# Two gated attention and feed-forward layers: the quantised FFN weights arrive as twelve plain float32 pieces cast on GpSimd, with new orders on all five queues

## The chip, the cores and the metric

One Trainium2 chip, all 8 cores. Each core has 4 of the 32 batches and a full copy of the weights; no core talks to another. The metric is the device time of the slowest core in microseconds. The kernel before takes 200.16 us (median of 3 runs, 199.96 to 200.25).

## The reference, cut to what matters

```python
x = x + tanh(g_xattn[0]) * attention0(layernorm(x), ctx)        # softmax(xn @ ctx.T) @ ctx
x = x + tanh(g_ffn[0])   * routed_lora(layernorm(x), A, B, Wr, br)
x = x + tanh(g_xattn[1]) * attention1(layernorm(x), ctx, Wq, bq, Wk, bk)
x = x + tanh(g_ffn[1])   * quantised_ffn(layernorm(x), w_gate, w_up, w_down, ...)

# attention1: Q = xn @ Wq.T + bq; K = ctx @ Wk.T + bk; softmax(Q @ K.T / 32) @ ctx
# quantised_ffn: rows of bf16(xn) * inv_gate and bf16(xn) * inv_up are scaled to +-127 and rounded;
#   gate = codes_g @ w_gate.T * scales, up = codes_u @ w_up.T * scales
#   inter = clip(silu(gate) * up, -10, 10), quantised again, @ w_down.T * scales
```

x and ctx are (32, 128, 1024) float32. w_gate and w_up are (512, 1024), w_down is (1024, 512), all float32 arrays that hold whole numbers up to 127, so a bf16 copy of them is exact.

## The kernel before, in words

A core holds 4 batches b of 128 tokens, D = 1024. TensorE computes K for all 4 batches and folds Wq into it: 16 weight chunks of 128 columns make kT (chunks 0 to 7, 512 columns wide) and gT (chunks 8 to 23 by index, since the last eight weight chunks are used once for each pair of batches, 256 columns wide). Step `project.u` is one of 192 units: u // 8 is the chunk, u % 8 the block of its contraction; a unit is three matmuls (high x high, high x low, low x high), since every float32 operand is split in two fp32r parts.

For this split, each chunk passes through four queues: SyncE's DMA queue loads it into one of 3 rooms of `w_raw` (`load_chunk`, L315; from chunk 5 on it waits until VectorE has split the chunk three before), ScalarE writes the high part (`upper_weights`, L488, waits for the matmuls of the chunk two before), VectorE the low part (`lower_weights`, L852), and TensorE may begin the chunk (`project`, L650 to L656). There are two rooms for split parts.

Between the units of `project` stand the steps of attention 0, the LoRA layer and attention 1 of the four batches. For example `turn1` (transposes of the normalised x, L662), `scores0` (L682), `turn_probs0`, `pv0` (L694 to L696), `turn2`, `low` (L715), `turn_low`, `lora` (L729 to L731), `turn3`, `scores1` (L756 and, last, L757), `turn_probs1` (L762), `pv1`. The FFN steps (`turn_u`, `turn_g`, `gate`, `up`, `turn_inter`, `down`) come at the end. Each engine runs its own list from `SCHEDULE`, strictly in order; there is no planner at run time. A step that waits holds everything behind it in the list of that engine.

Steps that the change and the prediction touch:

- VectorE `halve.0` (L984) scales the row `s_wup` once its DMA has landed, `halve.1` (L987) the row `s_wdown`. In the list of before `halve.0` stands right ahead of `scores1.0` (the row maximum, L974).
- GpSimd computes the reciprocal roots of the layer norms (`var1` to `var4`, L399 to L408), splits ctx (`split_ctx`, L413), and issues three casting loads (`load_ffn`, L416: float32 in HBM, bf16 in SBUF): w_up into `wuT`, w_down into `wdT`, w_gate into `wgT`, which lies in the room of `ctx_raw`.
- SyncE's queue loads everything else. The five rows of scales (`load_row`, L358) go to `ctxT_raw`, which is free after `scores0.3`.
- ScalarE copies the high part of ctx (`upper_ctx`, L483) once the DMA of ctx has landed.

```python
            def halve(n):
                if n == 0:
                    v.wait_ge(row_loaded[3], 16)
                    nc.vector.tensor_scalar(swu_bc, swu_bc, 0.5, None, ALU.mult).then_inc(swu_halved, 1)
```

Of the kernel before, what the change touches and what calls it, by code (L numbers as in the profile page):

```python
# [29 lines left out]
project.47 scores0.2 turn2.1 project.48 low.1 project.49-53 turn_probs0.2 turn_low.1 project.54-55 lora.1 pv0.2  # L30
project.56 turn1.3 project.57-62 turn2.2 project.63 low.2 project.64-68 scores0.3 project.69-74 turn_low.2
project.75-87 lora.2 project.88-94 turn_probs0.3 project.95-98 pv0.3 project.99-117 turn2.3 project.118-119 low.3
project.120-126 turn_low.3 project.127-128 turn3.0 project.129-133 scores1.0 project.134-136 turn_probs1.0 turn3.1
lora.3 project.137-139 pv1.0 project.140-151 scores1.1 project.152-158 turn_probs1.1 project.159-166 pv1.1
project.167-175 turn3.2 project.176-191 turn_u.0 turn_g.0 scores1.2 gate.0 turn_probs1.2 turn3.3 pv1.2 scores1.3 up.0
turn_u.1 turn_probs1.3 turn_g.1 pv1.3 gate.1 turn_inter.0 down.0 up.1 turn_g.2 turn_u.2 gate.2 up.2 turn_g.3 turn_u.3
# [3 lines left out]
ctxT.0 first.0 ctxT.1 first.2 first.1 ctxT.2-3 first.3 ctxT.4-7 stats1.0 norm1.0 weights.2 bias.0 project.7 scores0.0  # L40
stats1.1 norm1.1 small.0 turn_probs0.0 weights.3 pv0.0 project.15 norm2.0 stats1.2 weights.4 scores0.1 project.23
low.0 route.0 project.31 weights.5 split_up.0 turn_probs0.1 norm1.2 turn_low.0 weights.6 lora.0 pv0.1 stats1.3 norm2.1
project.39 low.1 weights.7 scores0.2 route.1 project.47 turn_low.1 turn_probs0.2 norm1.3 lora.1 pv0.2 norm2.2
project.55 weights.8 norm3.0 low.2 weights.9 route.2 project.63 scores0.3 weights.10 turn_low.2 weights.11 lora.2
# [13 lines left out]
project.119 weights.16 low.3 turn_low.3 weights.17 turn3.0 project.127 scores1.0 weights.18 turn_probs1.0 turn3.1
project.135 mean3.3 mean4.0 project.143 weights.19-20 scores1.1 norm4.0 project.151 turn_probs1.1 project.159
weights.21-22 mean4.1 project.167 project.175 weights.23 norm4.1 turn3.2 project.183 scale_g.0 scale_u.0 project.191  # L60
turn_u.0 turn_g.0 scale_g.1 scores1.2 turn_probs1.2 turn3.3 gate.0 scale_u.1 mean4.2 scores1.3 turn_probs1.3 norm4.2
turn_u.1 turn_g.1 scale_i.0 mean4.3 turn_inter.0 norm4.3 scale_g.2 scale_u.2 turn_g.2 turn_u.2 gate.1 scale_g.3 gate.2
# [1033 lines left out]
```

## Time and profile before

| | |
|---|---|
| median of 3 runs | 200.16 us |
| the profiled execution | 198.42 us |
| its span on the slowest core (core 1) | 196.4 us |
| spans of the eight cores | 190.6 to 196.4 us |
| TensorE matmul busy on core 1 | 179.1 us, 91% |
| VectorE, ScalarE, GpSimd busy | 130.9, 110.9, 55.4 us |
| DMA | 27.76 MB moved; 28.62 MB read from HBM |

The span counts from the first to the last instruction of a core. Matmuls overlap, so TensorE's busy time is no measure of its speed; what counts in it is where it is not busy, and its granted clock.

### The profile page before, as it was taken

What the parts mean: (1) busy time and instruction counts of PE and PEld (TensorE: products, weight loads), DVE (VectorE), ACT (ScalarE), POOL (GpSimd) and SP (SyncE); (2) the same over time, 40 slices, a digit from 0 to 9 for tenths busy, and PEclk for the clock granted to TensorE, in tenths of its full rate; (3) what the DMA queues carried; (4) which work ended last, traced back from release to release, by engine and by line L of the source; (5) the groups of instructions that cost most, each with busy time, mean ns of one, the idle gap of its engine ahead of it and who ended that gap; (6) DMA issues with size and microseconds to landing.
All of it is one profiled execution on the core that took longest, in us unless ns stands there. A gap on an engine that the chain in (4) does not pass through costs nothing.

```text
span 196.4 us, 3057 instructions; the slowest of 8 cores (190.6 to 196.4 us)
## 1 busy us (share of the span) xinstructions
PE 179.1 (91%) x1172; PEld 150.7 (77%) x1172; DVE 130.9 (67%) x224; ACT 110.9 (56%) x194; POOL 55.4 (28%) x65
## 2 busy tenths in 40 slices
...
GB/s 128 258 330 330 205 279 288 264 256 168 72 58 3 107 0 0 157 167 254 214 134 121 154 204 201 259 206 170 229 2 5 0 0 0 2 81 29 0 107 213
DMA packets 12590, 27.76 MB, mean 141 GB/s; under 512 B 1696, under 2 KB 4768, under 8 KB 12576
## 3 DMA queue, kind: packets, MB, share of 16 engines
q1 hardware_dynamic: 9968, 24.43, 39.1%
q0 software_dynamic: 2608, 3.15, 11.8%
...
HBM read 28.62 MB, written 2.10 MB: 156 GB/s over the span
## 4 chain that ended last, share of the span: by engine, by line
PE 53%; SPq 13%; DMA 12%; DVE 12%; ACT 5%; issue 2%; POOL 1%; DVEq 0%; ACTq 0%
PE kg L656 9%; PE kg L650 9%; PE kg L653 9%; DMA ctxT_raw<-in_s_wup_dram 7%; SPq L339 5%; DMA ctx_raw<-in_ctx_dram 5%; PE double L798 4%; PE single L715 3%; DVE sm L990 3%; SPq L336 2%; DVE kT_room L998 2%; PE double L756 2%; PE single L682 2%; PE double L662 2%; PE double L694 2%
## 5 line engine op out<-in xcount | busy, mean ns | idle before, releaser
L650 PE MATMUL kg<-kT_parts,w_parts 128*128 128x256 f32 x128 | 37.5, 293 | 0.0
L656 PE MATMUL kg<-kT_parts,w_parts 128*128 128x256 f32 x128 | 36.5, 285 | 0.0
L653 PE MATMUL kg<-kT_parts,w_parts 128*128 128x256 f32 x128 | 36.4, 285 | 0.0
L852 DVE TENSOR_TENSOR w_parts<-w_raw,w_parts 128x1024 fp32r<-128x1024 f32 x22 | 26.8, 1220 | 10.1 <-ACT w_parts L488 10.0
L650 PE MATMUL kg<-ctxT_parts,w_parts 128*128 128x512 f32 x64 | 26.7, 417 | 1.3 <-ACT w_parts L466 1.3
L488 ACT ACTIVATE w_parts<-w_raw 128x1024 fp32r<-128x1024 f32 x22 | 23.2, 1054 | 4.7 <-PE kg L656 3.9
L653 PE MATMUL kg<-ctxT_parts,w_parts 128*128 128x512 f32 x64 | 25.2, 394 | 0.2 <-DVE ctxT_parts L858 0.2
L656 PE MATMUL kg<-ctxT_parts,w_parts 128*128 128x512 f32 x64 | 25.2, 394 | 0.0
L650 PEld LDWEIGHTS kg<-kT_parts,w_parts 128*128 128x128 f32 x128 | 24.9, 195 | 0.3
L653 PEld LDWEIGHTS kg<-kT_parts,w_parts 128*128 128x128 f32 x128 | 24.8, 194 | 0.3
L656 PEld LDWEIGHTS kg<-kT_parts,w_parts 128*128 128x128 f32 x128 | 24.7, 193 | 0.0
L399 POOL TENSOR_SCALAR var_eps<-sq_sum 128x1 f32<-128x1 f32 x12 | 3.1, 261 | 74.9 <-ACT deviations L550 74.8
L401 POOL TENSOR_TENSOR rstd<-var_eps,minus_half 128x1 f32<-128x1 f32 x16 | 10.0, 630 | 21.5 <-DVE var_eps L902 20.5
L907 DVE TENSOR_SCALAR xn<-xs,neg_mean,rstd 128x1024 f32<-128x1024 f32 x12 | 10.6, 881 | 7.4 <-POOL rstd L401 6.9
L650 PEld LDWEIGHTS kg<-ctxT_parts,w_parts 128*128 128x128 f32 x64 | 12.1, 188 | 4.2 <-ACT w_parts L466 1.7
L413 POOL TENSOR_TENSOR ctx_parts<-ctx_raw,ctx_parts 128x1024 fp32r<-128x1024 f32 x4 | 9.5, 2383 | 19.4 <-ACT ctx_parts L483 19.4
L656 PEld LDWEIGHTS kg<-ctxT_parts,w_parts 128*128 128x128 f32 x64 | 12.0, 188 | 2.9 <-DVE w_parts L847 0.4
L653 PEld LDWEIGHTS kg<-ctxT_parts,w_parts 128*128 128x128 f32 x64 | 12.1, 189 | 2.6 <-DVE ctxT_parts L858 0.8
L550 ACT ACTIVATE deviations<-xs,neg_mean 128x1024 bf16<-128x1024 f32 x12 | 13.8, 1151 | 0.4
L510 ACT ACTIVATE xT<-double 128x512 f32<-128x512 f32 x16 | 8.7, 593 | 8.3 <-PE double L662 8.3
L503 ACT ACTIVATE gT<-kg 128x256 f32<-128x256 f32 x16 | 6.1, 382 | 8.2 <-PE kg L656 7.9
L499 ACT ACTIVATE kT_parts<-kg,bk_col 128x512 fp32r<-128x512 f32 x8 | 5.5, 688 | 6.9 <-PE kg L656 6.8
...
## 6 DMA issues: line engine op xcount, KB each, us to landing
...
```

Source lines behind the costliest of these rows:

```text
L339: sp.dma_start(xs[:, b, :], x[b]).then_inc(x_loaded[b], 16)
L401: ins = nc.gpsimd.tensor_tensor(rstd[:, b, n:n + 1], var_eps[:, b, n:n + 1], minus_half[:, :], ALU.pow)
L413: nc.gpsimd.tensor_tensor(ctx_parts[b][:, 1, :], ctx_raw[:, b % 2, :], ctx_parts[b][:, 0, :].bitcast(F32), ALU.subtract).then_inc(ctx_lo_d ...
L488: nc.scalar.activation(w_hi[:, i % 2, :, :].rearrange("p k m -> p (k m)"), w_raw[:, i % RAW, :], ACT.Copy).then_inc(w_hi_done.sem, 1)
L510: nc.scalar.activation(xT[:, b % 2, 4 * h:4 * h + 4, :].rearrange("p k t -> p (k t)"), banks(b, h), ACT.Copy).then_inc(copied[name].sem, 1)
L550: nc.scalar.activation(deviations[:, :], xs[:, b, :], ACT.Square, bias=neg_mean[:, b, n:n + 1], accum_out=sq_sum[:, b, n:n + 1]).then_inc( ...
L650: nc.tensor.matmul(bank, w_hi[:, i % 2, k, :], of_hi, start=(k == 0), stop=False)
L653: nc.tensor.matmul(bank, w_hi[:, i % 2, k, :], of_lo, start=False, stop=False)
L656: ins = nc.tensor.matmul(bank, w_lo[:, i % 2, k, :], of_hi, start=False, stop=(k == KD - 1))
L798: ins = nc.tensor.matmul(ffn_bank[b][h], qT[:, k, :], w[:, k, :], start=(k == 0), stop=(k == KD - 1))
L852: nc.vector.tensor_tensor(w_lo[:, i % 2, :, :].rearrange("p k m -> p (k m)"), w_raw[:, i % RAW, :], w_hi[:, i % 2, :, :].rearrange("p k m ...
L907: nc.vector.tensor_scalar(dst, xs[:, b, :], neg_mean[:, b, n:n + 1], rstd[:, b, n:n + 1], ALU.add, ALU.mult).then_inc(ready.sem, 1)
```

## The change

The three casting loads of GpSimd's queue go. Twelve plain float32 loads on SyncE's queue (`piece.0` to `piece.11`, 512 KB each) take their place: eight pass through the two rooms of `ctx_raw` (w_up, then w_down), four go to the four quarters of `ctxT_raw` (w_gate). GpSimd casts each with a `tensor_copy` of 128x1024 into the bf16 arrays. `ROW_ROOM` makes the rows of scales wait for the cast that frees their place. All five orders are new.

```diff
     "tensor": """
-project.0-1 project.8-9 warm.0 project.2 project.10 project.3 warm.1 project.11 project.4-7 project.12-15 turn1.0
-scores0.0 project.16-17 turn_probs0.0 project.18-22 pv0.0 turn1.1 project.23 scores0.1 project.24-27 turn2.0
-project.28 low.0 project.29-30 turn_probs0.1 project.31-38 turn_low.0 project.39-42 lora.0 pv0.1 project.43-46 turn1.2
...
+warm.0 project.0-1 warm.1 project.8-9 project.2 project.10 project.3 project.11 turn1.0 project.4-7 scores0.0
+project.12-14 turn1.1 project.15 scores0.1 project.16-17 turn_probs0.0 project.18-19 pv0.0 project.20-24 turn_probs0.1
+project.25-27 turn2.0 project.28-31 low.0 project.32-37 turn_low.0 project.38-39 lora.0 project.40 pv0.1 turn1.2
...
+lora.2 project.88-94 pv0.3 project.95-111 turn2.3 project.112-114 low.3
+project.115-123 turn_low.3 project.124-129 turn3.0 project.130-137 lora.3 scores1.0 project.138-140 turn_probs1.0
...
     "vector": """
-weights.12 turn_probs0.3 weights.13 pv0.3 weights.14 norm2.3 weights.15 norm3.1 low.3 weights.16 route.3 turn_low.3
-weights.17 halve.0 scores1.0 norm3.2 weights.18 turn_probs1.0 lora.3 pv1.0 weights.19 scores1.1 weights.20 norm3.3
-codes.0 turn_probs1.1 weights.21 pv1.1 weights.22 scales.0 weights.23 codes.1 scales.1 scores1.2 turn_probs1.2 gate.0
-pv1.2 scores1.3 halve.1 silu.0 turn_probs1.3 scale_i.0 pv1.3 codes.2 gate.1 scales.2 down.0 codes.3 scales.3 gate.2
...
+weights.11 turn_probs0.3 lora.2 weights.12 pv0.3 weights.13 norm2.3 weights.14 norm3.1 weights.15 low.3 route.3
+weights.16 turn_low.3 weights.17 norm3.2 lora.3 scores1.0 weights.18 turn_probs1.0 pv1.0 norm3.3 weights.19-20
+scores1.1 halve.0 weights.21 turn_probs1.1 codes.0 pv1.1 weights.22 scales.0 weights.23 halve.1 codes.1 scales.1
+scores1.2 turn_probs1.2 gate.0 pv1.2 silu.0 scores1.3 turn_probs1.3 scale_i.0 pv1.3 codes.2 scales.2 down.0 gate.1
...
     "scalar": """
-small.0 turn_probs0.0 weights.3 turn1.1 mean2.0 weights.4 ctx.1 turn2.0 scores0.1 project.23 split_up.0 low.0
-project.31 turn_probs0.1 weights.5 project.39 turn_low.0 weights.6 mean3.0 mean2.1 turn1.2 project.47 turn2.1
...
+ctx.0 scores0.0 turn_probs0.0 weights.3 scores0.1 split_up.0 mean2.0 ctx.1 turn_probs0.1 project.23 turn2.0
+weights.4-5 project.31 ctx.2 low.0 ctx.3 turn_low.0 weights.6 mean3.0 project.39 mean2.1 turn1.2 turn2.1 project.47
...
     "gpsimd": """
-var1.0 ctx.0 var1.1 var2.0 var1.2 ctx.1 var2.1 var1.3 ctx.2 var3.0-1 var2.2 ctx.3 var3.2 var2.3 load_ffn.0 load_ffn.2
-load_ffn.1 var3.3 var4.0 codes.0 var4.1 codes.1 gate.0 var4.2 silu.0 codes.2 var4.3 gate.1 codes.3 down.0 gate.2
+var1.0-1 ctx.0 var1.2 var2.0 ctx.1 var1.3 ctx.2-3 var2.1 var3.0 var2.2 cast.0 var3.1 cast.1-5 var3.2 cast.6 var2.3
+cast.7-11 var3.3 var4.0 codes.0 var4.1 codes.1 gate.0 var4.2 silu.0 codes.2 var4.3 codes.3 gate.1 down.0 gate.2
 silu.1-2 gate.3 silu.3 down.1-2
     "sync": """
-ctxT.0 first.0 ctxT.1 first.2 first.1 ctxT.2-3 first.3 ctxT.4-7 x.0 bias.0 w.2 ctx.0 x.1 ii.0 small.0 w.3 up.0 w.4
-down.0 x.2 ctx.1 x.3 w.5-7 ctx.2-3 w.8-12 row.0 w.13 row.1 w.14-15 row.2 w.16-18 row.3 w.19-20 row.4 w.21-23 store.0-7
+first.0 ctxT.0-1 first.2 ctxT.2 x.0 ctxT.3 first.1 ctxT.4-7 x.1 first.3 small.0 bias.0 w.2 ctx.0 x.2 w.3 ctx.1 up.0
+x.3 w.4 down.0 w.5 ii.0 ctx.2-3 w.6-8 piece.0 w.9-10 piece.1-2 w.11 piece.3-4 w.12 piece.5 w.13 piece.6 w.14-15
+piece.7-8 w.16-17 piece.9-11 row.0 w.18 row.1-2 w.19-21 row.3 w.22-23 row.4 store.0-7
...
+        ffn_piece = w_up_pieces + w_down_pieces + w_gate_pieces
+        ffn_piece_dst = wu_dst + wd_dst + wg_dst
+        ffn_piece_room = [ctx_raw[:, n % 2, :] for n in range(8)] + [late[:, n * D:(n + 1) * D] for n in range(4)]
...
+            ROW_ROOM = [0, 1, 3, 3]
+
+            def load_piece(n):
+                if n < 2:
+                    sp.wait_ge(ctx_lo_done.sem, ctx_lo_done.at(NB - 1))
+                elif n < 6:
+                    sp.wait_ge(wu_cast.sem, wu_cast.at(n - 2))
+                elif n < 8:
+                    sp.wait_ge(wd_cast.sem, wd_cast.at(n - 6))
+                elif n == 8:
+                    sp.wait_ge(scores[0].sem, scores[0].at(NB - 1))
...
+                sp.dma_start(room, ffn_piece[n]).then_inc(piece_loaded[n], 16)
+
             def load_row(n):
-                if n == 0:
-
-                    sp.wait_ge(scores[0].sem, scores[0].at(NB - 1))
+                if n < 4:
+                    sp.wait_ge(wg_cast.sem, wg_cast.at(ROW_ROOM[n]))
...
-            def load_ffn(n):
+            def cast_piece(n):
+                pool.wait_ge(piece_loaded[n], 16)
                 if n == 0:
                     pool.wait_ge(chunk_done.sem, chunk_done.at(KD - 1))
-                    nc.gpsimd.dma_start(wuT[:, :, :], w_up_T.rearrange("(k p) i -> p k i", p=P)).then_inc(wu_loaded, 16)
...
+                if n == 8:
+
+                    pool.wait_ge(wd_cast.sem, wd_cast.at(KI - 1))
+                done = (wu_cast, wd_cast, wg_cast)[n // 4]
+                nc.gpsimd.tensor_copy(ffn_piece_dst[n], ffn_piece_room[n]).then_inc(done.sem, 1)
```

`gate`, `up` and `down` on TensorE wait for the last cast of their weights in place of the load.

## Rows read from the trace of the kernel before

**Rows 1.** All cores: span and mean granted clock (three of the eight).
```profile
core 1: 196.4 us, clock 0.991
core 2: 194.8 us, clock 1.000
core 3: 190.6 us, clock 0.997
```

**Rows 2.** Busy time by windows, core 1: window, then busy of each engine.
```profile
core 1: us, PE busy (x) PEld busy (x) DVE busy (x) ACT busy (x) POOL busy (x), PEclk, DMA share, GB/s
112.00:116.00 4.00, 4.00 (x37) 4.00 (x36) 1.21 (x1) 1.19 (x3) 0.00 (x0) 1.00 0.95 210
116.00:120.00 4.00, 0.90 (x8) 0.70 (x6) 1.10 (x3) 0.44 (x3) 0.00 (x0) 1.00 0.96 174
120.00:124.00 4.00, 3.93 (x18) 3.41 (x19) 2.22 (x6) 2.38 (x6) 0.00 (x0) 0.68 1.05 231
```

**Rows 3.** Timeline of core 1, PE and then DVE: the wait and its releaser.
```profile
120.07 0.33 PE L762 MATMUL double<-ident,probs 128*128 128x128 f32 x1 [3.17 <-ACT probs L517]
...
118.89 0.43 DVE L984 TENSOR_SCALAR ctxT_raw<-ctxT_raw 128x512 f32<-128x512 f32 x1 [5.69 <-DMA ctxT_raw<-in_s_wup_dram]
```

**Rows 4.** PE timelines, last matmuls of scores1.1: cores 1, 2 and 3.
```profile
132.58 0.39 PE L757 MATMUL double<-key_bias,ones 128*128 128x128 f32 x2
...
130.96 0.39 PE L757 MATMUL double<-key_bias,ones 128*128 128x128 f32 x2
...
126.73 0.39 PE L757 MATMUL double<-key_bias,ones 128*128 128x128 f32 x2
```

**Rows 5.** PE timelines, last matmuls of scores1.0: cores 1, 2 and 3.
```profile
115.44 0.39 PE L757 MATMUL double<-key_bias,ones 128*128 128x128 f32 x2
...
117.06 0.39 PE L757 MATMUL double<-key_bias,ones 128*128 128x128 f32 x2
...
114.12 0.39 PE L757 MATMUL double<-key_bias,ones 128*128 128x128 f32 x2
```

**Rows 6.** Waits of PE on core 2: total, times, longest.
```profile
PE double L762 <- ACT probs L517: 1.4, 1, 1.4
PE single L715 <- ACT xT L510: 1.4, 1, 1.4
```

**Rows 7.** DMA queues, core 1: packets, MB, share of 16 engines over the span.
```profile
q1 hardware_dynamic: 9968, 24.43, 39.1%
q0 software_dynamic: 2608, 3.15, 11.8%
```

**Rows 8.** Timeline of POOL, core 1: small cast, ctx split, code rows, a root, a casting load.
```profile
1.53 0.29 POOL L387 CAST ident<-ident 128x128 bf16<-128x128 f32 x1
...
66.50 2.40 POOL L413 TENSOR_TENSOR ctx_parts<-ctx_raw,ctx_parts 128x1024 fp32r<-128x1024 f32 x1 [8.12 <-ACT ctx_parts L483]
...
102.35 0.55 POOL L401 TENSOR_TENSOR rstd<-var_eps,minus_half 128x1 f32<-128x1 f32 x1
102.85 1.40 POOL L420 DMA_DIRECT2D wuT<-in_w_up_T_dram  x1
...
135.00 2.17 POOL L433 TENSOR_TENSOR kT_room<-kT_room,ctxT_raw 128x1024 f32<-128x1024 bf16 x1 [4.34 <-ACT kT_room L565]
```

**Rows 9.** Timeline of DVE, core 1: operations beside GpSimd's, and one alone.
```profile
68.15 1.30 DVE L907 TENSOR_SCALAR xn<-xs,neg_mean,rstd 128x1024 f32<-128x1024 f32 x1
...
135.07 3.19 DVE L998 TENSOR_TENSOR kT_room<-kT_room,ctxT_raw 128x1024 f32<-128x1024 bf16 x1
...
165.78 1.22 DVE L998 TENSOR_TENSOR kT_room<-kT_room,ctxT_raw 128x1024 f32<-128x1024 bf16 x1
```

**Rows 10.** Timeline of PE, core 1: 36 matmuls of project in a row, first and last.
```profile
99.81 0.28 PE L650 MATMUL kg<-kT_parts,w_parts 128*128 128x256 f32 x1
...
104.07 0.29 PE L656 MATMUL kg<-kT_parts,w_parts 128*128 128x256 f32 x1
```

**Rows 11.** Groups of core 1: the two halves of the weight split.
```profile
L852 DVE TENSOR_TENSOR w_parts<-w_raw,w_parts 128x1024 fp32r<-128x1024 f32 x22 | 26.8, 1220 | 10.1 <-ACT w_parts L488 10.0
L488 ACT ACTIVATE w_parts<-w_raw 128x1024 fp32r<-128x1024 f32 x22 | 23.2, 1054 | 4.7 <-PE kg L656 3.9
```

**Rows 12.** Page of core 1: GB/s in 40 slices of 4.91 us.
```profile
GB/s 128 258 330 330 205 279 288 264 256 168 72 58 3 107 0 0 157 167 254 214 134 121 154 204 201 259 206 170 229 2 5 0 0 0 2 81 29 0 107 213
```

**Rows 13.** Timeline of ACT, core 1: ctx.1 at its DMA.
```profile
37.40 1.06 ACT L483 ACTIVATE ctx_parts<-ctx_raw 128x1024 fp32r<-128x1024 f32 x1 [2.54 <-DMA ctx_raw<-in_ctx_dram]
```

More of the change, by code:

```diff
@@ L26 @@
     "tensor": """
[L27 to L36 removed]
+warm.0 project.0-1 warm.1 project.8-9 project.2 project.10 project.3 project.11 turn1.0 project.4-7 scores0.0
+project.12-14 turn1.1 project.15 scores0.1 project.16-17 turn_probs0.0 project.18-19 pv0.0 project.20-24 turn_probs0.1
+project.25-27 turn2.0 project.28-31 low.0 project.32-37 turn_low.0 project.38-39 lora.0 project.40 pv0.1 turn1.2
+project.41-47 turn2.1 project.48 low.1 project.49 scores0.2 project.50 turn_low.1 project.51 turn_probs0.2
+project.52-55 lora.1 project.56 pv0.2 turn1.3 project.57-64 turn2.2 scores0.3 low.2 project.65-75 turn_low.2
+project.76-80 turn_probs0.3 project.81-87 lora.2 project.88-94 pv0.3 project.95-111 turn2.3 project.112-114 low.3
+project.115-123 turn_low.3 project.124-129 turn3.0 project.130-137 lora.3 scores1.0 project.138-140 turn_probs1.0
+turn3.1 project.141-143 pv1.0 project.144-151 scores1.1 project.152-158 turn_probs1.1 project.159-167 pv1.1
+project.168-182 turn3.2 project.183-191 turn_u.0 turn_g.0 scores1.2 gate.0 turn_probs1.2 turn3.3 pv1.2 up.0 scores1.3
+turn_u.1 turn_probs1.3 turn_g.1 pv1.3 turn_inter.0 gate.1 down.0 up.1 turn_g.2 turn_u.2 gate.2 up.2 turn_u.3 turn_g.3
 gate.3 up.3 turn_inter.1 down.1 turn_inter.2 down.2 turn_inter.3 down.3
@@ L39 @@
     "vector": """
[L40 to L44, printed above, removed]
@@ new lines @@
+small.0 weights.2 scores0.0 project.7 stats1.2 scores0.1 turn_probs0.0 project.15 weights.3 pv0.0 stats1.3 norm2.0
+turn_probs0.1 project.23 weights.4 split_up.0 low.0 norm1.2 weights.5 route.0 project.31 turn_low.0 lora.0 pv0.1
+weights.6 norm2.1 project.39 norm1.3 project.47 low.1 weights.7 route.1 scores0.2 turn_probs0.2 turn_low.1 lora.1
+pv0.2 project.55 weights.8 norm2.2 weights.9 project.63 norm3.0 low.2 route.2 weights.10 scores0.3 turn_low.2
+weights.11 turn_probs0.3 lora.2 weights.12 pv0.3 weights.13 norm2.3 weights.14 norm3.1 weights.15 low.3 route.3
@@ L50 @@
+weights.16 turn_low.3 weights.17 norm3.2 lora.3 scores1.0 weights.18 turn_probs1.0 pv1.0 norm3.3 weights.19-20
+scores1.1 halve.0 weights.21 turn_probs1.1 codes.0 pv1.1 weights.22 scales.0 weights.23 halve.1 codes.1 scales.1
+scores1.2 turn_probs1.2 gate.0 pv1.2 silu.0 scores1.3 turn_probs1.3 scale_i.0 pv1.3 codes.2 scales.2 down.0 gate.1
+codes.3 scales.3 gate.2 silu.1-2 scale_i.1 gate.3 scale_i.2 silu.3 down.1 scale_i.3 down.2-3
 """,
     "scalar": """
-ctxT.0 first.0 ctxT.1 first.2 first.1 ctxT.2-3 first.3 ctxT.4-7 project.7 weights.2 turn1.0 ctx.0 project.15 scores0.0
@@ L58 @@
[L58 to L62, printed above, removed]
@@ L63 @@
-scale_u.3 turn_g.3 turn_u.3 scale_i.1 gate.3 turn_inter.1 scale_i.2 turn_inter.2 scale_i.3 turn_inter.3
+first.0 ctxT.0-1 first.2 ctxT.2-3 first.1 ctxT.4-7 turn1.0 first.3 project.7 small.0 weights.2 turn1.1 project.15
+ctx.0 scores0.0 turn_probs0.0 weights.3 scores0.1 split_up.0 mean2.0 ctx.1 turn_probs0.1 project.23 turn2.0
+weights.4-5 project.31 ctx.2 low.0 ctx.3 turn_low.0 weights.6 mean3.0 project.39 mean2.1 turn1.2 turn2.1 project.47
+weights.7 low.1 scores0.2 turn_low.1 turn_probs0.2 project.55 weights.8 mean3.1 turn1.3 mean2.2 project.63 weights.9
@@ new lines @@
+turn2.2 low.2 weights.10 project.71 scores0.3 turn_low.2 weights.11 turn_probs0.3 project.79 weights.12 project.87
+mean3.2 weights.13 project.95 mean2.3 project.103 weights.14 turn2.3 weights.15 project.111 low.3 weights.16
+project.119 turn_low.3 weights.17 project.127 turn3.0 project.135 weights.18 scores1.0 turn_probs1.0 mean3.3 turn3.1
+weights.19 mean4.0 project.143 weights.20 norm4.0 scores1.1 project.151 weights.21 turn_probs1.1 project.159
+project.167 weights.22 mean4.1 weights.23 norm4.1 project.175 scale_g.0 turn3.2 project.183 scale_u.0 project.191
@@ L374, in _ @@
             run("sync", {"first": load_first, "ctxT": load_ctxT, "w": load_chunk, "ctx": load_ctx, "x": load_x, "bias": load_bias, "small": load_small,
-                 "ii": load_ii, "up": load_up, "down": load_down, "row": load_row, "store": store})
+                 "ii": load_ii, "up": load_up, "down": load_down, "piece": load_piece, "row": load_row, "store": store})
             sp.wait_ge(out_stored, 16 * NB * NH)
```

33 lines of the change are left out of this document (19 added, 14 removed).

## The prediction

> **What bounds the kernel now.** I read the view of the cores first. The metric is the slowest core, and the cores do the same work, yet their spans differ by up to 5.8 us [rows 1]. So the question is what core 1 loses that core 3 does not.
>
> The windows of core 1 answer it. TensorE is full, at full clock, until 116 us; then it is busy for 0.90 of 4 us, and in the next 4 us it works at a mean clock of 0.68, that is partly at 1.2 in place of 2.4 GHz [rows 2]. The timelines name the chain: the transpose of the first probabilities of attention 1 stood idle for 3.17 us on ScalarE's exponent, which waits for VectorE's row maximum, and VectorE stood in `halve.0` for 5.69 us until the DMA of s_wup landed [rows 3]. A preparatory step of no haste blocks the list ahead of an urgent one.
>
> To size it, take two marks on TensorE: the ends of scores1.0 and of scores1.1. Behind the second mark every core needs the same: 196.4 - 132.58 = 63.8 us on core 1, 63.8 on core 2, 63.9 on core 3 [rows 1, 4]. Between the marks core 3 takes 126.73 - 114.12 = 12.6 us, core 2 13.9, core 1 17.1 [rows 4, 5]. Core 3 had almost no hole, so the hole costs core 1 4.5 us (3.2 idle, the rest the clock) and core 2 1.3. Core 2 is late at the first mark instead, 2.9 us behind core 3, and 1.4 of that is its wait at `low` for the copies of a transpose [rows 5, 6].
>
> **The change part by part.**
>
> *halve.0 and halve.1 move.* halve.0 now stands behind scores1.1 and its row is loaded behind chunk 21. It is VectorE work of 0.43 us wherever it stands. The hole goes on all cores: core 1 falls to 196.4 - 4.5 = 191.9, core 2 to 194.8 - 1.3 = 193.5, core 3 stays at 190.6. **What is late next** is core 2's early part, so the term is not 4.5 but 196.4 - 193.5 = **2.9 us**. Nothing waits for halve.0 until GpSimd's `gate.0`, near the end.
>
> *The start.* x.0 and x.1 now load ahead of first.3, ctx.1 ahead of up, x.3, w.4 and down. ScalarE stood for 2.54 us in ctx.1 before [rows 13], and `turn2.0`, on which `low.0` depends, stands behind it. By the sizes in the lists, the old order brings 8.7 MB down up to the end of ctx.1, the new one 6.8. I take all of core 2's 1.4 us at `low` [rows 6] as gone: **-1.4**. Against it, ctx.2 and ctx.3 now stand around ScalarE's `low.0`. In the new order 10.3 MB come down up to the end of ctx.2. The first eight slices delivered (128 + 258 + 330 + 330 + 205 + 279 + 288 + 264) x 4.91 us = 10.2 MB by 39.3 us [rows 12]; ctx.1 landed some 3.7 us after its 8.7 MB by the same count, so ctx.2 lands between 40 and 43 us, and TensorE is due at turn_low.0 at about 42. After the landing come a ctx copy of 1.06 us, the exponent and three small operations, some 2.5 us. A wait of 0 to 3 us is possible; I take **+1.0**. The first 16 us are DMA-fed in both orders and I take them as equal, with bounds of -1.5 and +1.5.
>
> *Three casting loads out, twelve plain loads in.* The casting queue used 11.8% of the 16 engines for 3.15 MB, the plain queue 39.1% for 24.43 MB [rows 7]. Twelve pieces are 6.3 MB, so 10.1% at the plain rate: the engines' work falls by 1.7% of the span, about 3 us, but its place matters more. It leaves the stretch behind 103 us, where the share stood at about 1 [rows 2, 8], for the one from about 60 us, where the engines moved a third to two thirds of their best [rows 12]. No chunk load has to wait behind it there.
>
> *The waits that this puts on SyncE.* Behind piece.2 (which waits for cast.0, and that for chunk 7) stands w.11; behind piece.4, w.12; behind row.0, w.18; behind row.2 (cast.11), w.19. I lay the lists side by side with 0.36 us for a unit of project (36 matmuls in 4.26 us, [rows 10]). From the end of chunk 7 (T), scores and transposes included, chunk 9 ends at T + 10, chunk 12 at about 21, chunk 17 at about 44. w.11 is issued at about T + 1.5 and wanted at T + 10; w.12 at T + 6, wanted at 13; cast.11 should end at about T + 31 and lets w.19 go, which is wanted at T + 44. Cost: **0**, with 8 us or more in hand, and still with a cast of twice the time.
>
> *Twelve casts on GpSimd.* No row shows one of this size. The cast of 128x128 took 0.29 us; two-input operations on 128x1024 took 2.2 to 2.4 [rows 8]. The bounds are 0.3 and 2.4 us; a cast reads half of what the latter read, and I take 1.2, nearest to their half. That is 14 us on an engine that is 28% busy, less the three issues it loses (1.40 us the first). Against the root calculations that stand behind casts (var3.2, var2.3), one cast of 1.2 is the delay, and none of their readers is due sooner.
>
> *VectorE beside the casts.* At 135.07 a two-input operation of VectorE took 3.19 us, with GpSimd at work until 137.17; alone it took 1.22 [rows 8, 9]. That is the rest of GpSimd's operation plus its own time: it was held until GpSimd ended. The norm that began at 68.15, beside a ctx split that ended at 68.90, ran to 69.45, 0.55 us behind it. In "SBUF — State Buffer", section "Who interferes with whom", the Trainium skill states this as a rule: a VectorE instruction with two SBUF inputs contends with a GpSimd instruction that reads SBUF, and the loser blocks entirely. The trace agrees, and the rule speaks against this change.
>
> The split of a chunk's low part is such a two-input operation. From the end of chunk i-2 to the readiness of chunk i run 1.05 + 1.22 us and some 0.2 of handing over [rows 11], while TensorE needs 24 x 0.118 = 2.84 us for the chunk between [rows 10]. So a pure stretch of project has only 0.4 us in hand, and a cast of 1.2 that starts just ahead of a split costs up to 0.8. The place to look is chunks 12 to 14: there are only units 95 to 111, and norm2.3, the split of chunk 14, cast.7 and cast.8 meet. Elsewhere scores, transposes or LoRA matmuls stand in the chunk. I take one full hit: **+0.8**, bounds 0 and 6. The Trainium skill ("GPSIMD Engine Reference", section on elementwise cycle accounting) gives 1.8 cycles an element at 1.2 GHz for good one-input loops; by that page's figures a cast would take about 1.5 us, an estimate, and the hit would be 1.1 in place of 0.8.
>
> *The tail.* Up to the last projection the total order of matmuls after scores1.1 is the same. halve.1 leaves a full stretch of VectorE (0.74 us), halve.0 enters one before it, gate.1 changes places with scales.2 and scores1.3 with up.0. I found a few tenths each way: **0**, bounds -1 and +1.
>
> **Sum.** 196.4 - 2.9 - 1.4 + 1.0 + 0.8 = 193.9 us of span; 2.0 us lie around the span (198.42 - 196.4), so 195.9 for an execution like the profiled one. That one ran 0.9% under the median of the runs. The ratio, 195.9 / 198.42 = 0.987, gives 197.6 on the median. But the spread between cores is itself made by when loads land, and an unprofiled run of 200.2 has more of the hole, not of the rest; I take half of that 1.7 us as lost with the hole: **196.8 us**.
>
> **The rivals.**
>
> 1. *Removed and nothing in its place, 0.62.* The above, 194 to 198.5. A measurement of this kernel tells 0.2% (0.4 us) from no change, so this case is faster throughout.
>
> 2. *ctx.2 late, 0.10.* ScalarE holds in ctx.2 on the slow-fed cores for 3 us where I took 1, and the clock falls with the hole, as it did for core 1: another 1.3. 196.8 + 3.3 = 200.1, no difference. For: ctx.1 did hold it, 2.54 us [rows 13]. Against: 6 units of project stand between low.0 and turn_low.0.
>
> 3. *The port, slower, 0.14.* Casts of 2.4 us, back to back from cast.7 to cast.11 (12 us, four chunks), alternate with the splits: each split then comes 2.4 - 0.4 = 2.0 us late, 4 x 2 = 8 us less the 0.8 taken, plus 1.3 of clock: 196.8 + 8.5 = 205.3. It decides from about 3.3 us of hits on (3.3 - 0.8 + 1.3 = 3.8, and 200.16 + 0.4 - 196.8 = 3.8): two splits at casts of 2.4 us, four at 1.2. For: held operations are in the trace. Against: the pieces arrive over 30 us, not at once, and casts read one input.
>
> 4. *The hole stays, 0.05.* Some other load lands late under a full queue and holds one list; only the reason changes. About 199.5 to 200.5.
>
> 5. *A cleaner start, 0.09.* All cores reach the level of core 3 or better, 190.6 + 2 - 1.5 at the start: 191 to 194.
>
> **How the numbers follow.** Rivals 1 and 5 are faster (0.71), and of 2 and 4 a third (0.05) and of 3 the mild end (0.03): 0.79. Same: 0.07. Slower: 0.14. The range leaves out the worst of rival 3 and the best of 5: 193.0 to 200.6.
>
> **What would show it.** Right: L984 with no idle time ahead; L762 without a wait of over 0.5 us and clock 1.00 between 112 and 128 us on every core; span minus the end of scores1.1 still 63.8; spans of the cores within 3 us; casts near 1.2 us; no wait of PE on w_parts over 1 us. Wrong: PE idle at turn_low.0 with ScalarE in L483; PE waiting for w_parts while L852 takes over 2 us beside a cast; ScalarE waiting for the DMA of w.18 or w.19.

## The result, and the profile of the changed kernel

The changed kernel takes 206.61 us (median of 4 runs, 205.43 to 208.34), the kernel before 200.16: ratio 1.0345, with a 95% interval of 1.0296 to 1.0393. It is slower, and lies outside the forecast range of 193.0 to 200.6 us. Ratios and intervals here and below come from the fast executions alone, since every kernel has some that run in a slower state, so a ratio can differ a little from the quotient of two medians. The profiled execution has a span of 205.1 us on its slowest core, and now every core is slow:

```profile
core 0: 205.1 us, clock 0.964
core 1: 198.7 us, clock 0.990
core 2: 200.3 us, clock 0.980
core 3: 200.9 us, clock 0.983
```

The foreseen part came about. Around 116 us, where core 1 had its hole [rows 2], TensorE is full at full clock. VectorE's halving no longer waits [rows 3], and the exponent is not waited for. The windows, then the timelines of VectorE and TensorE, all of core 1:

```profile
112.00:116.00 4.00, 4.00 (x36) 4.00 (x35) 2.17 (x6) 2.01 (x5) 1.24 (x1) 1.00 1.02 280
116.00:120.00 4.00, 4.00 (x37) 4.00 (x36) 2.44 (x3) 2.31 (x4) 3.56 (x3) 1.00 1.03 343
120.00:124.00 4.00, 4.00 (x33) 3.74 (x31) 1.47 (x3) 1.44 (x2) 0.00 (x0) 1.00 0.99 224
```
```profile
134.28 0.42 DVE L1011 TENSOR_SCALAR ctxT_raw<-ctxT_raw 128x512 f32<-128x512 f32 x1
...
125.14 0.30 PE L789 MATMUL double<-ident,probs 128*128 128x128 f32 x1
```

The loss lies earlier. The waits of TensorE on core 0 (total, times, longest) begin with these; the first and the third stand on all eight cores with the same 3.0 and 1.9 us:

```profile
PE single L747 <- DVE low_s L977: 3.0, 1, 3.0
PE kg L677 <- ACT ctxT_parts L498: 2.6, 2, 2.2
PE double L689 <- DVE xn L934: 1.9, 1, 1.9
```

The windows of core 0 show what each hole drags behind it: the granted clock falls to 0.61 and 0.67, that is for part of the window to 1.2 in place of 2.4 GHz:

```profile
40.00:44.00 4.00, 2.09 (x13) 1.56 (x12) 3.93 (x6) 1.00 (x4) 2.67 (x2) 0.96 0.40 109
44.00:48.00 4.00, 4.00 (x14) 3.16 (x14) 2.59 (x3) 1.18 (x3) 0.00 (x0) 0.61 0.68 228
...
52.00:56.00 4.00, 1.74 (x8) 1.12 (x6) 3.96 (x3) 0.00 (x0) 4.00 (x2) 1.00 0.20 65
56.00:60.00 4.00, 3.29 (x10) 2.63 (x11) 2.13 (x5) 0.93 (x2) 0.30 (x1) 0.67 0.55 198
```

VectorE is busy through both holes (3.93 and 3.96 of 4 us), but not with more work. Its timeline on core 0, and GpSimd's, for the same stretches:

```profile
39.28 2.99 DVE L934 TENSOR_SCALAR xn<-xs,neg_mean,rstd 128x1024 f32<-128x1024 f32 x1 [0.78 <-POOL rstd L429]
...
49.94 0.81 DVE L934 TENSOR_SCALAR xn<-xs,neg_mean,rstd 128x1024 f32<-128x1024 f32 x1
50.67 3.43 DVE L879 TENSOR_TENSOR w_parts<-w_raw,w_parts 128x1024 fp32r<-128x1024 f32 x1
54.02 0.15 DVE L974 RECIPROCAL sm<-sm 128x1 f32<-128x1 f32 x1
54.21 2.11 DVE L976 TENSOR_SCALAR router<-router,sm,gates 128x8 f32<-128x8 f32 x1
56.36 0.29 DVE L977 TENSOR_TENSOR low_s<-single,router 128x128 f32<-128x128 f32 x1
```
```profile
39.36 2.36 POOL L441 TENSOR_TENSOR ctx_parts<-ctx_raw,ctx_parts 128x1024 fp32r<-128x1024 f32 x1
...
50.52 5.77 POOL L441 TENSOR_TENSOR ctx_parts<-ctx_raw,ctx_parts 128x1024 fp32r<-128x1024 f32 x2 [7.85 <-ACT ctx_parts L510]
```

The norm at 39.28 takes 2.99 us, the same operation at 49.94 takes 0.81. It ends at 42.27, after GpSimd's split of ctx.1 (41.72), and `turn2.0` starts at 42.32. GpSimd's splits of ctx.2 and ctx.3 stand back to back from 50.52 to 56.29: a weight split of 1.22 us takes 3.43, and `scale_low`, a matter of 128x8 elements, 2.11. It ends at 56.32, `low_s` is made at 56.36, and `turn_low.0` follows. In the kernel before, core 1's ctx.2 was split at 66.50 [rows 8]; the new orders, which free the ctx rooms early for the pieces, moved it here. The Trainium skill says in "SBUF — State Buffer", section "Who interferes with whom", that VectorE shares a pair of ports with GpSimd, and that two-port modes, which a `tensor_scalar` can enter, contend like instructions with two SBUF inputs do. The trace agrees: the norm, a `tensor_scalar` with one SBUF input of size, was held (2.99 us against 0.81) as the weight split was (3.43 against 1.22).

The casts themselves are short. All of them by groups on core 0 (busy, mean ns), and a single one:

```profile
L453 POOL CAST wdT<-ctx_raw 128x1024 bf16<-128x1024 f32 x4 | 5.7, 1424 | 8.1 <-DMA ctx_raw<-in_w_down_T_dram 8.1
L453 POOL CAST ctx_raw<-ctxT_raw 128x1024 bf16<-128x1024 f32 x4 | 5.0, 1250 | 5.9 <-DMA ctxT_raw<-in_w_gate_T_dram 5.9
L453 POOL CAST wuT<-ctx_raw 128x1024 bf16<-128x1024 f32 x4 | 4.9, 1226 | 6.2 <-DMA ctx_raw<-in_w_up_T_dram 4.9 <-PE kg L683 1.3
```
```profile
95.38 1.04 POOL L453 CAST wuT<-ctx_raw 128x1024 bf16<-128x1024 f32 x1 [3.15 <-DMA ctx_raw<-in_w_up_T_dram]
```

Two marks locate the rest: the start of the last matmuls of scores1.0 and scores1.1, as in [rows 4, 5] (us), and the tail, the span less the second mark.

| core | before: marks | tail | after: marks | tail |
|---|---|---|---|---|
| 0 | 114.08, 128.19 | 63.8 | 129.26, 138.67 | 66.4 |
| 1 | 115.44, 132.58 | 63.8 | 123.85, 133.28 | 65.4 |
| 3 | 114.12, 126.73 | 63.9 | 125.29, 134.71 | 66.2 |
| 5 | 114.87, 130.86 | 63.8 | 125.99, 135.41 | 67.5 |

The gap between the marks is 9.4 us on all cores. Less work stands in it now (lora.3 and four units of project have moved ahead), but its being the same everywhere says that the hole is gone. Up to the second mark TensorE does the same steps in both kernels, so this mark can be compared directly. The tail is 1.6 to 3.7 us longer. The slowest core is 205.1 - 196.4 = 8.7 us later: 138.67 - 132.58 = 6.1 at the second mark and 66.4 - 63.8 = 2.6 behind it.

### The profile page after: what moved, and what is told of

The parts are those of the page before. It is cut to its first block, busy times and chain, and to the rows that moved or that the text cites. A ratio compares the mean times of both kernels' runs of the same rounds, so it can differ in the third digit from the quotient of the medians.

```text
span 205.1 us, 3079 instructions; the slowest of 8 cores (198.7 to 205.1 us)
## 1 busy us (share of the span) xinstructions
PE 184.1 (90%) x1172; PEld 153.3 (75%) x1172; DVE 138.3 (67%) x224; ACT 111.1 (54%) x194; POOL 68.6 (33%) x74
## 4 chain that ended last, share of the span: by engine, by line
PE 72%; DVE 14%; DMA 6%; ACT 4%; SPq 1%; issue 1%; POOL 0%
PE kg L677 13%; PE kg L683 13%; PE kg L680 13%; DMA ctxT_raw<-in_ctx_T_dram 6%; PE double L825 4%; PE single L742 4%; PE double L689 4%; PE single L709 3%; PE double L783 3%; DVE sm L1017 2%; DVE w_parts L879 2%; DVE xn L934 2%; PE single L689 2%; PE double L851 1%; PE double L721 1%; PE double L723 1%
## 5 line engine op out<-in xcount | busy, mean ns | idle before, releaser
L879 DVE TENSOR_TENSOR w_parts<-w_raw,w_parts 128x1024 fp32r<-128x1024 f32 x22 | 30.1, 1367 | 14.4 <-ACT w_parts L515 14.3
L677 PE MATMUL kg<-ctxT_parts,w_parts 128*128 128x512 f32 x64 | 28.1, 439 | 2.6 <-ACT ctxT_parts L498 2.6
L680 PE MATMUL kg<-ctxT_parts,w_parts 128*128 128x512 f32 x64 | 26.7, 417 | 0.4 <-DVE ctxT_parts L885 0.4
L683 PE MATMUL kg<-ctxT_parts,w_parts 128*128 128x512 f32 x64 | 26.9, 420 | 0.0
L677 PEld LDWEIGHTS kg<-kT_parts,w_parts 128*128 128x128 f32 x128 | 24.5, 191 | 0.2
L680 PEld LDWEIGHTS kg<-kT_parts,w_parts 128*128 128x128 f32 x128 | 24.5, 191 | 0.2
L683 PEld LDWEIGHTS kg<-kT_parts,w_parts 128*128 128x128 f32 x128 | 24.4, 191 | 0.0
L934 DVE TENSOR_SCALAR xn<-xs,neg_mean,rstd 128x1024 f32<-128x1024 f32 x12 | 13.0, 1087 | 6.2 <-POOL rstd L429 5.1
L677 PEld LDWEIGHTS kg<-ctxT_parts,w_parts 128*128 128x128 f32 x64 | 12.9, 202 | 5.7 <-ACT ctxT_parts L498 2.8
L680 PEld LDWEIGHTS kg<-ctxT_parts,w_parts 128*128 128x128 f32 x64 | 12.9, 201 | 3.6 <-DVE ctxT_parts L885 1.5
L441 POOL TENSOR_TENSOR ctx_parts<-ctx_raw,ctx_parts 128x1024 fp32r<-128x1024 f32 x4 | 10.5, 2644 | 14.9 <-ACT ctx_parts L510 14.8
L683 PEld LDWEIGHTS kg<-ctxT_parts,w_parts 128*128 128x128 f32 x64 | 12.7, 199 | 3.1 <-DVE w_parts L874 0.4
L988 DVE SCALAR_TENSOR_TENSOR xs<-double,xs 128x1024 f32<-128x1024 f32 x4 | 4.9, 1224 | 9.1 <-PE double L758 9.1
L689 PE MATMUL double<-ident,xn 128*128 128x128 f32 x64 | 8.5, 277 | 1.9 <-DVE xn L934 1.9
```

The source lines that it names most:

```text
L441: nc.gpsimd.tensor_tensor(ctx_parts[b][:, 1, :], ctx_raw[:, b % 2, :], ctx_parts[b][:, 0, :].bitcast(F32), ALU.subtract).then_inc(ctx_lo_d ...
L677: nc.tensor.matmul(bank, w_hi[:, i % 2, k, :], of_hi, start=(k == 0), stop=False)
L680: nc.tensor.matmul(bank, w_hi[:, i % 2, k, :], of_lo, start=False, stop=False)
L683: ins = nc.tensor.matmul(bank, w_lo[:, i % 2, k, :], of_hi, start=False, stop=(k == KD - 1))
L689: ins = nc.tensor.transpose(bank[:, k * P:(k + 1) * P], src[:, (4 * h + k) * P:(4 * h + k + 1) * P], ident[:, :])
L879: nc.vector.tensor_tensor(w_lo[:, i % 2, :, :].rearrange("p k m -> p (k m)"), w_raw[:, i % RAW, :], w_hi[:, i % 2, :, :].rearrange("p k m ...
```

## The experiments

Ratios are to the kernel before, timed on the same chip. The chips of four batches gave the kernel before medians between 198.1 and 200.9 us, so I compare ratios, and marks and tails in the traces. The changed kernel itself was timed in another batch than runs 3 to 5, so differences of their ratios carry both intervals. No kernel leaves out a part of the computation.

**Run 1, the halvings alone** (kernel before). Edit, VectorE's list:

```
-weights.17 halve.0 scores1.0 ... scores1.1 ... weights.23 codes.1 ... scores1.3 halve.1 silu.0
+weights.17 scores1.0 ... scores1.1 halve.0 ... weights.23 halve.1 codes.1 ... scores1.3 silu.0
```

> The kernel before, with only the two row scalings of VectorE moved to where the change puts them (halve.0 behind scores1.1, halve.1 behind the last weights split). If the hole before the second attention was that step and nothing else is late behind it, the slowest core drops from 196.4 us of span to about 193.5 and the time by 2.5 to 4 us (ratio to before 0.980 to 0.988), with no idle time of TensorE above 0.5 us ahead of turn_probs1.0. If another load is as late (a rival), the hole stays and the ratio is 0.995 to 1.005.

Measured: 0.9877 (0.9733 to 1.0021), and the gap between the marks is 12.2 to 12.5 us on all cores in place of 12.3 to 17.1. The tail, though, is 64.3 us or more on every core in place of 63.8 to 63.9, so about 0.5 us of the gain goes again behind the second mark. The same kernel was measured in two more batches, since this interval is wide.

> The first run again (kernel before with only the two halvings moved), now beside the others on one chip, since its interval of 0.973 to 1.002 could not say whether the hole alone is worth as much as everything together. Theory 1 (only the hole counted): 0.985 to 0.988, no slower than the run with the old loads in the new orders. Theory 2 (the early orders are worth something of their own): 0.990 to 0.995, with the run in the new orders 0.5% or more below it.

> The kernel before with only the two halvings moved, on one chip with the best version: 0.988 to 0.995 of before by its two earlier runs. Both theories as for the best version.

Measured: 0.9951 (0.9902 to 1.0000) and 0.9872 (0.9822 to 0.9922). The hole was real. The three batches put its worth at 0.5 to 1.3%; only the last interval lies wholly below 1.

**Run 2, the new loading in the old orders** (kernel before with the halvings moved as in run 1; pieces placed as early as the old ctx splits allow). Edit beside the halvings:

```
-gpsimd: ctx.3 var3.2 var2.3 load_ffn.0 load_ffn.2 load_ffn.1 var3.3
+gpsimd: ctx.3 cast.0-3 var3.2 cast.4 var2.3 cast.5-11 var3.3
-sync:   w.8-12 row.0 w.13 row.1 w.14-15 row.2 ...
+sync:   w.8-12 piece.0-1 w.13 piece.2-3 w.14 piece.4-5 w.15 piece.6 w.16 piece.7-8 w.17 piece.9-11 row.0 ...
```

> The new way of loading alone: twelve plain pieces and twelve casts on GpSimd, all other orders as in the kernel before, the two halves moved as in the run before this one. If casts that lock the SBUF port against VectorE are what makes the changed kernel slow (theory P-casts), this is 3 to 8 us above the run with only the halves moved, and TensorE waits for w_parts. If the casts are harmless and the harm is in where the ctx splits stand (theory P-splits), it is within 1 us of the run with only the halves moved, ratio to before 0.975 to 0.99.

Measured: 1.0429 (1.0326 to 1.0531). Both theories missed. The waits of core 0 (all engines) and GpSimd's timeline show queues, not the port:

```profile
ACT w_parts L515 <- DMA w_raw<-in_w_chunks_dram: 11.5, 4, 5.7
DVE xn L934 <- POOL rstd L429: 11.2, 6, 5.4
POOL wdT L453 <- DMA ctx_raw<-in_w_down_T_dram: 10.4, 3, 4.8
POOL wuT L453 <- DMA ctx_raw<-in_w_up_T_dram: 9.6, 2, 5.3
```
```profile
106.55 1.04 POOL L453 CAST wdT<-ctx_raw 128x1024 bf16<-128x1024 f32 x1 [4.77 <-DMA ctx_raw<-in_w_down_T_dram]
107.67 0.19 POOL L427 TENSOR_SCALAR var_eps<-sq_sum 128x1 f32<-128x1 f32 x1
```

cast.4 stands 4.77 us for its piece with var2.3 behind it, and VectorE's norm waits for that root (TensorE's longest wait there, 4.4 us, is for this norm). Chunk loads stand behind waiting pieces on SyncE. Eight of the twelve pieces use two rooms in turn, so they need the rooms early. The old orders with their late ctx splits do not carry the new loading; that the late splits alone are the reason is argued from these waits, and no run moves them alone.

**Runs 3 and 4, one hole each** (changed kernel). Run 3 puts ScalarE's copy of ctx.1 behind turn2.0, so that GpSimd's split starts later. Run 4 lets GpSimd's splits of ctx.2 and 3 wait for norm2.1 and leaves the lists of ScalarE and SyncE alone.

```
-scalar: mean2.0 ctx.1 turn_probs0.1 project.23 turn2.0
+scalar: mean2.0 turn_probs0.1 project.23 turn2.0 ctx.1
```
```
-gpsimd: var1.3 ctx.2-3 var2.1 var3.0
+gpsimd: var1.3 var2.1 ctx.2-3 var3.0
+                if b == 2:
+                    pool.wait_ge(xn2_ready.sem, xn2_ready.at(1))
```

> The changed kernel, with only ScalarE's ctx.1 put behind turn2.0, so that GpSimd's split of ctx.1 cannot start beside norm2.0. P-splits: norm2.0 takes 0.8 us in place of 3.0, the 1.9 us of idle TensorE ahead of turn2.0 and the slow clock behind it go, and the time falls by 2.5 to 4 us from 206.6 to about 203.3 (ratio to before 1.01 to 1.022). If the wait came from the chain ahead of norm2.0 (its statistics, the root), it stays within 0.7 us of the changed kernel.

> The changed kernel, with GpSimd's splits of ctx.2 and ctx.3 held until norm2.1 is done; ScalarE's and SyncE's lists stay. P-splits: route.0 and the split of chunk 5 run at their own speed, the 3.0 us of idle TensorE ahead of turn_low.0 and the slow clock behind it go, and the time falls by 3.5 to 5 us to about 202.3 (ratio to before 1.005 to 1.018), unless the splits hit another step where they now stand. If ScalarE's copies of ctx.2 and ctx.3 around low.0 were the cause (rival 2 of the prediction), nothing changes: 206 to 207.

Measured: run 3 1.0185 (1.0063 to 1.0307), run 4 1.0050 (0.9984 to 1.0117), against 1.0345. Each takes away its own hole on all cores and leaves the other (in run 3 the wait at turn_low.0 is 1.4 to 3.6 us). In run 3 the norm ahead of turn2.0 takes 0.81 us. First wait of TensorE on core 0, run 3, then run 4:

```profile
PE single L747 <- DVE low_s L977: 3.6, 1, 3.6
```
```profile
PE double L691 <- DVE xn L936: 1.9, 1, 1.9
```

In run 4 ScalarE copies ctx.2 and ctx.3 at the same place of its list as in the changed kernel, and the hole is gone: ScalarE's hold was not its cause.

**Run 5, both edits.**

> Both edits of the two runs before at once: ScalarE's upper part of ctx.1 behind turn2.0, and GpSimd's splits of ctx.2 and 3 behind norm2.1. Theory 1 (each of the two waits of TensorE has its own GpSimd split as its cause): both waits are gone and the gains add, 206.6 - 3.6 - 5.7 = 197.3 us, that is 0.985 of the kernel before. Theory 2 (the early stretch is full, and what is pushed out of it at one place comes back at the next): 200 to 201 us, no better than the better of the two alone, with a wait of 1.5 us or more at one of the turns.

Measured: 0.9954 (0.9913 to 0.9995). Both waits are gone and the clock is 0.993 to 1.000 on all cores. Theory 1 holds in its mechanism, but its 0.985 lies outside the interval. The two gains add up to 4.6% apart and 3.9% together, a difference that the intervals of runs 3 and 4 don't resolve. GpSimd's split of ctx.1 still hits VectorE, but a weight split with little haste: TensorE waits 0.62 us for it on core 0. Timelines of core 0, GpSimd and VectorE:

```profile
41.41 2.39 POOL L443 TENSOR_TENSOR ctx_parts<-ctx_raw,ctx_parts 128x1024 fp32r<-128x1024 f32 x1 [3.75 <-ACT ctx_parts L512]
```
```profile
37.69 0.81 DVE L936 TENSOR_SCALAR xn<-xs,neg_mean,rstd 128x1024 f32<-128x1024 f32 x1 [0.78 <-POOL rstd L429]
42.30 2.57 DVE L881 TENSOR_TENSOR w_parts<-w_raw,w_parts 128x1024 fp32r<-128x1024 f32 x1 [1.84 <-ACT w_parts L517]
```

**Run 6, the tail of before.** Run 5 with every step behind scores1.1 in the old order on four engines (the halvings stay where the change puts them, and weights.20, norm3.3 and norm4.0 stay ahead of scores1.1); on ScalarE for instance:

```
-norm4.1 project.175 scale_g.0 turn3.2 project.183 scale_u.0 project.191 turn_g.0 turn_u.0 scores1.2
+project.175 weights.23 norm4.1 turn3.2 project.183 scale_g.0 scale_u.0 project.191 turn_u.0 turn_g.0 scale_g.1 scores1.2
```

> The run with both edits, and every step behind scores1.1 in the order that the kernel before has on TensorE, VectorE, ScalarE and GpSimd. Theory 1 (the new orders behind scores1.1 cost the 1.2 to 3.7 us that the tail is longer than 63.8 us): the tail is back at 64.0 and the time is 1.5 to 2.5 us under the run with both edits alone. Theory 2 (the tail is longer from waits that come from ahead of it, or from the clock): the tail stays at 65.5 to 66.5 and the time within 0.5 us.

Measured: 0.9865 (0.9799 to 0.9932). The tail is 63.5 to 63.8 us on all cores, after 65.4 to 65.8 in run 5. Theory 1. The same kernel was measured again beside run 15 (the halvings alone):

> The best version again (pieces, both edits, tail of before), to have it on one chip with the other two. If the pieces and the new orders are worth something beyond the hole: 0.5% or more below the run with the halvings alone, near 0.987 of before. If only the hole counts: no difference between the two beyond 0.3%.

Measured: 0.9855 (0.9791 to 0.9920) beside 0.9872 (0.9822 to 0.9922). No difference that these runs can tell, and one of 0.5% is not excluded.

**Runs 11 and 12, which engine's order makes the tail.** Run 5 with the old tail on two engines only.

> The run with both edits, with the steps behind scores1.1 in the order of before on TensorE and ScalarE alone; VectorE and GpSimd keep the new order. The tail (span less the start of the scores1.1 bias) is 65.6 us with all orders new and 63.6 with all old. Theory 1 (ScalarE's new order, in which the transposes of up codes stand behind other work, makes TensorE wait): 63.6 to 64.2. Theory 2 (VectorE's new order does it, silu and the halvings ahead of scores1.3): 65.2 or more.

> The complement: VectorE and GpSimd as before behind scores1.1, TensorE and ScalarE in the new order. Theory 1: the tail stays at 65.2 or more. Theory 2: 63.6 to 64.2. If neither run comes back to 64.2, the orders only work together.

Measured, in one execution each: tails of 66.4 to 68.1 us and of 67.4 to 68.8. Both are worse than all new (65.4 to 65.8) or all old (63.5 to 63.8). Neither engine pair is the culprit alone; the lists match each other. Which steps clash stays open: the waits below are shorter than what the tails lose. First wait of TensorE in the tail on core 3, run 11, then run 12:

```profile
PE kg L791 <- ACT probs L546: 1.6, 1, 1.6
```
```profile
PE double L800 <- ACT kT_room L617: 1.4, 1, 1.4
```

**Run 7, the start of before** (run 5; the lists of four engines spliced behind scores0.0, SyncE's behind x.1).

> The run with both edits, and the start (up to scores0.0 on TensorE and VectorE, turn1.0 on ScalarE, x.1 on SyncE) in the order of the kernel before. Theory 1 (the new start moves x.0 ahead of ctxT.3 and pays for it with later arrivals of ctxT on the slowest core): TensorE's low clock ahead of 20 us is gone on core 0 and the time is 1 to 3 us lower. Theory 2 (the new start is as good as foreseen, 1.4 us gained): 1 to 2 us higher.

Measured: 1.0258 (1.0194 to 1.0322), and not by what either theory named. The splice puts `turn1.1` right behind `scores0.0` on TensorE, where three units of project stand between them in the changed kernel and seven in the kernel before. VectorE's old list makes the norm of that batch only behind its own `scores0.0`. So TensorE waits there, core 0:

```profile
28.29 1.76 PE L691 MATMUL double<-ident,xn 128*128 128x128 f32 x8 [3.55 <-DVE xn L936]
```

It says nothing on the worth of the two starts: that stays open.

**Run 8, each cast twice** (run 5).

```
+                nc.gpsimd.tensor_copy(ffn_piece_dst[n], ffn_piece_room[n]).then_inc(cast_once.sem, 1)
+                pool.wait_ge(cast_once.sem, cast_once.at(n))
                 nc.gpsimd.tensor_copy(ffn_piece_dst[n], ffn_piece_room[n]).then_inc(done.sem, 1)
```

> The run with both edits, and each of the twelve casts done twice, the second behind the first, so that GpSimd has 12.5 us more of casting (12 x 1.04) between 88 and 125 us. Theory 1 (the casts lie in slack and cost nothing where VectorE's splits of the weights are ahead of need): within 0.5 us of the run with both edits. Theory 2 (the rival of the prediction: each cast delays a split of VectorE and TensorE waits for it): about as much more again as the casts cost now, 2 to 6 us more, with TensorE waiting for w_parts in the late stretch.

Measured: 1.0176 (1.0081 to 1.0271), against 0.9954: 2.2% or 4.4 us for 12.5 us of casting more. The size is that of theory 2, the way is not. VectorE's weight splits between 85 and 125 us (mean ns) are no longer than with single casts; run 8 and run 5, core 3:

```profile
L883 DVE TENSOR_TENSOR w_parts<-w_raw,w_parts 128x1024 fp32r<-128x1024 f32 x9 | 11.8, 1309 | 4.3 <-ACT w_parts L519 4.3
```
```profile
L881 DVE TENSOR_TENSOR w_parts<-w_raw,w_parts 128x1024 fp32r<-128x1024 f32 x9 | 12.2, 1360 | 6.0 <-ACT w_parts L517 6.0
```

What waits longer is the loads: on core 5, from 64 to 130 us, ScalarE stands for chunk loads, and TensorE at turn2.3 for the root behind the casts:

```profile
ACT w_parts L519 <- DMA w_raw<-in_w_chunks_dram: 10.9, 5, 3.7
...
PE double L693 <- DVE xn L938: 1.6, 1, 1.6
```

In run 5 the first was 3.4 us and the second was not there. On core 0, the slowest, the span is 3.9 us longer than in run 5, and 2.5 of that lie in the tail (67.9 us against 65.4). There the casts reach TensorE through SyncE: row.2 waits for cast.11, and w.19 stands behind it and is issued at 122.28. ScalarE stands for that chunk, its copy of gT comes late, and TensorE waits 1.90 us for it. ScalarE, then TensorE:

```profile
131.25 1.06 ACT L519 ACTIVATE w_parts<-w_raw 128x1024 fp32r<-128x1024 f32 x1 [4.63 <-DMA w_raw<-in_w_chunks_dram]
```
```profile
PE kg L681 <- ACT gT L534: 1.9, 1, 1.9
```

So late casts cost through the lists behind them (pieces, rows, chunk loads, roots). TensorE's waits for w_parts in the late stretch stay small, 0.8 us in total on core 0 and 0.5 on core 5.

**Runs 9 and 13, the old loads in the new orders** (run 6 with the three casting loads). In run 9 they stand behind var2.3, and SyncE keeps the new list without pieces; in run 13 they stand where the casts stood, and SyncE's list from chunk 8 on is the old one.

> The three casting loads of the kernel before in the orders of the best run so far (both edits, tail of before, 0.9865 of before), without pieces and without casts. Theory 1 (the new way of loading is worth nothing by itself; what is gained over the kernel before comes from the orders): within 0.5% of 0.9865, VectorE's splits of the weights between 88 and 125 us at their undisturbed 1.23 us, and the gap from scores1.0 to scores1.1 at 9.4 us. Theory 2 (the pieces keep chunk loads punctual that the casting loads delay): 0.995 or more, with ScalarE waiting for the loads of the last chunks and TensorE for w_parts.

> As the run with the old loads in the new orders, but the casting loads stand where the casts stood (the first behind var2.2, the other two behind var3.1) and SyncE's list from chunk 8 on is that of the kernel before, with the rows between the chunks. Theory 1 (place, not kind, cost that run its 5%): TensorE's wait for gT near 130 us is gone, and the time is within 0.5% of the best version beside it. Theory 2 (casting loads themselves take the DMA time from the chunk loads wherever they stand): 1.5% or more above the best version, with ScalarE waiting for w_raw over 3 us at one place.

Measured: 1.0360 (1.0293 to 1.0427) and 1.0228 (1.0148 to 1.0309). The tail of run 13 is 63.5 to 63.8, but its second mark lies at 133.6 to 138.3 us, against 128.7 to 133.7 in the best version beside it. The largest wait of TensorE on core 3, run 9, then run 13, and the windows of core 3 in run 13 and in the best version (run 14):

```profile
PE kg L652 <- ACT gT L505: 5.1, 1, 5.1
```
```profile
PE kg L652 <- DVE w_parts L854: 4.1, 1, 4.1
```
```profile
100.00:112.00 12.00, 7.95 (x56) 7.71 (x55) 3.98 (x4) 3.72 (x6) 0.68 (x2) 0.86 1.03 204
```
```profile
100.00:112.00 12.00, 12.00 (x104) 12.00 (x103) 7.58 (x12) 6.57 (x13) 3.60 (x5) 1.00 1.02 330
```

The DMA engines are full in both (shares of 1.03 and 1.02), but move 204 GB/s in run 13 and 330 in the best version; on core 3 a chunk load needs a median of 8.9 us to land in the one and 6.8 in the other. Place alone brought back at most a part: theory 2. In these orders the pieces are worth 3.7% (1.0228 to 0.9855). With the halvings moved the old orders carry the old loads just as well (0.9872). Whether it is the casting kind or the three loads at once that starves the chunks, no run separates.

## Why the prediction was wrong

**The hole, -2.9.** Right in its mechanism: it went on all cores. In run 1 the latest second mark is 129.63 us in place of 132.58, which is the 2.9 of the sum. The tail gives some 0.5 us back, and the halvings alone bring 0.5 to 1.3% in place of 1.4.

**The casts, +0.8.** 1.2 us taken, 1.04 measured alone; the other estimate in the prediction, about 1.5 us, is also too high, and the measurement decides. Beside them VectorE's weight splits average 1.22 to 1.42 us (runs with pieces in the new orders, cores 0, 3 and 5) in place of 1.22, and TensorE has no wait for w_parts on core 0 from 88 to 125 us. The +0.8 was, if anything, too much. Rival 3, as put, did not come. That its 205.3 us lies near the measured 206.61 is luck: the resource was the one it named, the instructions were others.

**The waits on SyncE, 0.** Zero for the late chunks in the changed kernel: on core 0 the longest hold of ScalarE on a chunk load was 3.1 us and passed without TensorE stopping. But "*still with a cast of twice the time*" did not hold: with each cast done twice, run 8 is 2.2% slower than run 5, and on its slowest core ScalarE stands 4.63 us for w.19, a load that the prediction gave 8 us or more in hand.

**ctx.2 and ctx.3 on ScalarE, +1.0.** The place `turn_low.0` was right, the cause was not. ScalarE did not wait for the DMA of ctx.2; VectorE's small operation was held by GpSimd. The time was also misjudged: TensorE was taken to be due there at about 42 us, and in run 5, without either hole, it comes at 46.59 on core 1.

**The step that failed** is "*VectorE beside the casts*". It read the rule of the port correctly off two rows [rows 8, 9], even with a norm held by a ctx split, and then weighed it for the twelve new operations alone. The ctx splits of 2.4 us, each about twice as long as a cast, had been moved by the other half of the edit. They were followed on ScalarE ("*Against it, ctx.2 and ctx.3 now stand around ScalarE's `low.0`*") and not on GpSimd. So their holds on VectorE beside norm2.0 and route.0 stood in the sum at nothing. Cost by the runs: 3.9% of the time (1.0345 to 0.9954), some 8 us.

**The tail, 0 with bounds of -1 and +1.** Measured +1.6 to +3.7 us in the trace; all orders back to the old gives 0.9% (0.9954 to 0.9865). The prediction took TensorE's order up to the last projection as the same. It is not: pv1.1 moved by one unit, and turn3.2 by seven, from behind project.175 to behind project.182. It also missed that four lists have to fit each other.

**The start, -1.4.** Not shown. On core 0 a ctxT load landed so late that ScalarE stood 4.26 us for it until 15.70 us, and that core is the slowest; run 7, meant to price the start, did not. The second marks speak against a gain: 126.4 to 130.4 us in run 5, which has the new start and the new loading, and 126.4 to 129.6 in run 1, which has neither (two chips, one execution each).

**The sum in ratios:** 1.0345, less 3.9 for the ctx splits, less 0.9 for the tail, gives 0.9865, and the halvings alone give 0.9872 to 0.9951. What is left for the new loading and the new start together is nothing that these runs can tell.
